# A conditioned residual block: small tables first, factors picked from PSUM by a mask, one embedding job

## What was changed

The T and S tables and the one-hot rows now lie in 16 rows instead of 64 with gaps, so nothing has to be cleared before their loads; the low half is made by a per-row factor (`tab_low`). The two small tables are the first loads, the short constants (`csts`) go by ScalarE's queue, and the loads of `csta` come later. All four T units have positions ahead of the decoding. The condition is repeated over the 32 output rows of a decoding product, so that each PSUM row of a quadrant holds the same 480 values; VectorE multiplies them by a mask of 16 segments (`own_seg`) and sums over the segments (`pick`), in place of ScalarE's copy and the transfer. The embedding is one job of 512 columns, its first three chunks ahead of the last two pieces. `cstb` and `V` are loaded earlier, the x rows in two pairs, the first of them directly behind the last piece, and the orders on VectorE, ScalarE and GpSimd follow this.

```diff
--- before.py
+++ after.py
...
@@ -71,8 +72,8 @@
 L_END = L_G + 2 * KC * M
-JOBS = ["G0", "G1", "G2", "G3", "maskA", "maskB", "G4", "CP0", "ulast", "VcT", "G5", "CP1", "G6", "CP2", "CP3", "VA",
-        "G7", "VB", "XV0", "XV1", "XV2", "XV3", "mlp1", "hT0", "hidT", "hT1", "part_mlp", "vec", "hT2",
+JOBS = ["G0", "G1", "G2", "G3", "G4", "maskA", "maskB", "G5", "G6", "CP0", "ulast", "VcT", "G7", "CP1", "CP2", "CP3",
+        "VA", "VB", "XU", "XV0", "XV1", "XV2", "XV3", "hT0", "mlp1", "hT1", "hidT", "part_mlp", "vec", "hT2",
         "vecT", "part_low", "hT3", "VW", "zT0", "zT1", "zT2", "zT3"]
...
@@ -325,60 +324,49 @@
                 return ((sp, xT_in[half], (xT[:, chunks, :], d["xT"][:, chunks, :])),
                         (sp, t_in[half], (raw_ts[T_][:, chunks, :], d["W1T"][:, chunks, :])))
-            first_x, first_t = load_half(0)
-            load(*first_x)
+            load(sp, idx_in, (idx_oh[0:TWICE, :], d["idx_oh"][0:TWICE]))
+            load(sp, tab_in, (tab[:, 0:D], d["tab"][:, 0:D]))
+            for more in load_half(0):
+                load(*more)
+            load(sp, late_tab_in, (tab[:, D:3 * D], d["tab"][:, D:3 * D]))
             load(sp, csta_in, (csta[:, :], d["csta"]))
-            load(*first_t)
-
-            sp.wait_ge(idx_zeroed, 1)
-            load(sp, idx_in, *[(idx_oh[q * Q:q * Q + CLASSES, :], d["idx_oh"][q * Q:q * Q + CLASSES]) for q in range(2)])
-            sp.wait_ge(tab_zeroed, 1)
-            load(sp, tab_in, (tab[0:CLASSES, :], d["tab"]), (tab[Q:Q + CLASSES, :], d["tab"]))
             for more in load_half(1):
                 load(*more)
-            sp.wait_ge(sel_zeroed, 1)
-            load(sp, sel_in, (sel[0:CLASSES, :, :], d["sel"]))
-            sp.wait_ge(cpb_zeroed, 1)
-            load(sp, cpb_in, *[(cpb_raw[q * Q:q * Q + CLASSES, :], d["cp_b"]) for q in range(2)])
+            load(sp, late_tab_in, (sel[0:TWICE, :, :], d["sel"]), (cpb_raw[:, :], d["cp_b"]))
             load_piece(0)
-            load(sp, V_in, (Vraw[0:Q, :], d["V"][0:Q]),
-                 (idx_oh[3 * Q:3 * Q + 2 * CLASSES, :], d["idx_oh"][3 * Q:3 * Q + 2 * CLASSES]))
+            load(sp, V_in, (Vraw[:, :], d["V"]), (idx_oh[3 * Q:P, :], d["idx_oh"][3 * Q:P]), (idxp[:, :], d["idxp"]))
             sp.wait_ge(zeroed, 6)
             load(sp, b1_in, (rest[CLASSES:CLASSES + 1, :], d["int_b1"]))
             load_piece(1)
             load(sp, s_in, (raw_ts[S_][:, :, :], d["W1S"]))
+            load(sp, cstb_in, (cstb[:, :], d["cstb"]))
             for j in range(2, PIECES):
                 load_piece(j)
-            load(sp, cstb_in, (cstb[:, :], d["cstb"]))
-            load(sp, V_in, (Vraw[Q:3 * Q, :], d["V"][Q:3 * Q]), (idxp[:, :], d["idxp"]))
+            sp.wait_ge(tabr_ready, 4)
+            sp.wait_ge(stk_oh, 1)
+            sp.wait_ge(ohr_ready, 1)
+            load(sp, x0_in[0], (x0[:, 0:2, :], d["x0"][:, 0:2, :]))
             sp.wait_ge(lop_lo, 1)
+            load(sp, mnr_in[MNR_ORDER[0]], (mnr[:, MNR_ORDER[0], :, :], d["mnr"][MNR_ORDER[0]]))
             sp.wait_ge(op_used, UNITS)
-            load(sp, mnr_in[MNR_ORDER[0]], (mnr[:, MNR_ORDER[0], :, :], d["mnr"][MNR_ORDER[0]]))
-            to_features(sp, KC - 1)
             load(sp, mnr_in[MNR_ORDER[1]], (mnr[:, MNR_ORDER[1], :, :], d["mnr"][MNR_ORDER[1]]))
             sp.wait_ge(vb_first, 1)
             load(sp, mnr_in[MNR_ORDER[2]], (mnr[:, MNR_ORDER[2], :, :], d["mnr"][MNR_ORDER[2]]))
-            sp.wait_ge(tabr_ready, 4)
-            sp.wait_ge(stk_oh, 1)
-            sp.wait_ge(ohr_ready, 1)
-            for t in range(2):
-                load(sp, x0_in[t], (x0[:, t, :], d["x0"][t]))
-            load(sp, mlp_in, (hid[:, :], d["mlp_b1"]), (vec, d["mlp_b2"]))
             wait_job(sp, "VB")
             load(sp, mnr_in[MNR_ORDER[3]], (mnr[:, MNR_ORDER[3], :, :], d["mnr"][MNR_ORDER[3]]))
+            load(sp, x0_in[1], (x0[:, 2:4, :], d["x0"][:, 2:4, :]))
             sp.wait_ge(dec_used, PIECES)
-            load(sp, ring_in[MLP1], (staged(MLP1)[:, 0:M, :], d["mlp_W1"]))
-            for t in range(2, TILES):
-                load(sp, x0_in[t], (x0[:, t, :], d["x0"][t]))
+            load(sp, ring_in[BLK_H], (staged(BLK_H), d["W1H"]))
+            sp.wait_ge(xop_lo, 2)
+            load(sp, mlp1_in, (mlp1_w[:, :, :], d["mlp_W1"]))
+            load(sp, mlp_in, (hid[:, :], d["mlp_b1"]), (vec, d["mlp_b2"]))
+            for m in range(2):
+                load(sp, mlp2_in[m], (mlp2_at[m][:, :, :], d["mlp_W2"][m]))
             sp.wait_ge(vab_ready, 2)
             for g in range(2):
                 load(sp, b1_in, (rest[g * QUADS:(g + 1) * QUADS, :], VAB[RANK::Q, g, :]))
-            load(sp, ring_in[BLK_H], (staged(BLK_H), d["W1H"]))
-            load(sp, ring_in[MLP2], (staged(MLP2), d["mlp_W2"][2]))
-            sp.wait_ge(xop_lo, 2)
-            load(sp, mlp2_in[0], (mlp2_at[0][:, :, :], d["mlp_W2"][0]))
-            load(sp, mlp2_in[1], (mlp2_at[1][:, :, :], d["mlp_W2"][1]))
-            sp.wait_ge(r1, 2)
+            wait_job(sp, "mlp1")
+            load(sp, mlp2_in[2], (mlp2_at[2][:, :, :], d["mlp_W2"][2]))
             load(sp, ring_in[BLK_W2], (staged(BLK_W2), d["W2"]))
             wait_job(sp, "CP3")
             load(sp, b2_in, (b2_raw[:, :], d["int_b2"]))
...
@@ -509,31 +489,31 @@
                 nc.scalar.activation(W1[:, X, HI, c, :], wx[:, c, :], ACT.Copy).then_inc(wx_hi[c], 1)
             a, b, c, e = MNR_ORDER
-            rows_of_p(0)
-            rows_of_p(1)
+            rows_of_p()
+            wx_first(a)
             wx_first(b)
             wx_high(a)
+            x_norm(0)
+            ts_scaled(0)
+            wx_high(b)
             wx_first(c)
-            wx_high(b)
-            wx_first(e)
-            wx_high(c)
-            x_norm(0)
-            wx_high(e)
-            ts_scaled(0)
             x_norm(1)
             ts_scaled(1)
+            wx_high(c)
+            wx_first(e)
+            wx_high(e)
             nc.scalar.activation(silu_warm[:, :], mhalf[:, :], ACT.Silu, bias=0.0)
             h_norm(0)
-            act.wait_ge(mlp1_sum, 1)
...
@@ -667,14 +650,14 @@
                 m, k = divmod(j, 2)
                 if k == 0 and m >= 2:
-                    pe.wait_ge(u_row, m - 1)
+                    pe.wait_ge(u_picked, m - 1)
                 for n, chunks in enumerate(piece_parts(j)):
                     if n == 0:
                         pe.wait_ge(ring_in[j % SLOTS], 16 * (j // SLOTS + 1))
                     else:
                         pe.wait_ge(dec_end_in, 16)
                     for c in range(KC)[chunks]:
-                        last = nc.tensor.matmul(UB[m % 2][c * Q:(c + 1) * Q, 0:BANK], cond[:, k, :], piece(j)[:, c, :],
+                        last = nc.tensor.matmul(UB[m % 2][c * Q:(c + 1) * Q, 0:BANK], cond_rep[:, k, :], piece(j)[:, c, :],
                                                 start=(k == 0), stop=(k == 1))
                 last.then_inc(dec_used, 1)
@@ -687,31 +670,48 @@
                                                 start=(k == 0), stop=(k == 1))
                 last.then_inc(job_ready, 1)
+            def embed(chunks):
+
+                pe.wait_ge(xop_lo, 2)
+                for c in chunks:
+                    pe.wait_ge(ust_ready, c + 1)
+                    for n, (u_part, x_part) in enumerate(PASSES):
+                        last = nc.tensor.matmul(XU[:, :], Uop[:, u_part, c, :], xop[:, x_part, c, :],
+                                                start=(c == 0 and n == 0), stop=(c == KC - 1 and n == 2))
+                if c == KC - 1:
+                    last.then_inc(job_ready, 1)
+
             def h_gain(t):
                 nc.tensor.matmul(claim(f"CP{t}")[:, :], OHr[:, t * P:(t + 1) * P], tabr[:, 2 * D:3 * D], start=True,
                                  stop=True).then_inc(job_ready, 1)
...
-            pe.wait_ge(zeroed, 3)
-            warm_up(4)
-            pe.wait_ge(csta_in, 16)
+            pe.wait_ge(zeroed, 1)
+            warm_up(5)
             pe.wait_ge(ohr_ready, 1)
             pe.wait_ge(tabr_ready, 2)
             gain(0)
             gain(1)
             warm_up(1)
             gain(2)
-            warm_up(3)
+            warm_up(8)
             unit_product(0)
+            gain(3)
+            unit_product(1)
+            gain(4)
+            unit_product(2)
+            masks()
+            pe.wait_ge(csta_in, 16)
             for m in range(MPIECES):
+                if m + 5 < UNITS:
+                    gain(m + 5)
                 if m + 3 < UNITS:
-                    gain(m + 3)
-                if m + 1 < UNITS:
-                    unit_product(m + 1)
-                if m == 0:
-                    masks()
+                    unit_product(m + 3)
+                if m == MPIECES - 1:
+                    XU = claim("XU")
+                    embed(range(KC - 1))
                 decode(2 * m)
                 for t in GAINS_AT.get(m, ()):
@@ -722,25 +722,13 @@
                 if m == 1:
```

(176 more changed lines are left out.)

243 lines of the change are left out of this document (122 added, 121 removed).

## The program it belongs to

```python
# layer 0: a weight of rank 30 that depends on the batch
U = (cond @ W_dec + b_dec).reshape(B, 513, 30)        # W_dec is 256 x 15390
param = einsum('bik,kj->bij', U, V)                   # V is 30 x 512
x = x + x @ param[:, :-1] + param[:, -1:]
# layer 1: six branches, each 512 wide, side by side
h = ln(ln(x, pw_g[path], pw_b[path]), cp_g[comp], cp_b[comp])
t = ln(x, tm_g[comp], tm_b[comp])
s = ln(x, ms_g[scale], ms_b[scale])
m, n, r = (x + mlp_ln(v) for v in (cond, cond_64, fside))   # one row per batch each
w = softmax(aw)
cat = concatenate([w[0]*h, w[1]*t, w[2]*m, w[3]*n, w[4]*r, w[5]*s], -1)
x = x + ln(silu(cat @ int_W1 + int_b1) @ int_W2 + int_b2, int_g, int_be)
```

## Baseline

| what | before |
|---|---|
| median of 3 runs | 157.23 us (155.57 to 157.91) |
| the profiled execution's time | 157.23 us |
| span of its slowest core (core 5) | 155.4 us |
| spans of all cores | 148.7 to 155.4 us |
| TensorE busy | 134.7 us (87%) |
| VectorE, ScalarE, GpSimd busy | 83.6, 55.7, 61.8 us |
| moved by the transfers | 34.05 MB, 219 GB/s over the span |

### Its profile

How to read it: one execution, slowest core, us unless ns; L and a number is a source line. 1 busy time by engine, 2 the same in 40 slices (tenths; PEclk the granted TensorE clock), 3 DMA queues, 4 the chain that set the end, 5 groups by cost and what they waited for, 6 DMA issues and landing times.

```text
span 155.4 us, 1926 instructions; the slowest of 8 cores (148.7 to 155.4 us)
## 1 busy us (share of the span) xinstructions
PE 134.7 (87%) x650; PEld 83.1 (53%) x650; DVE 83.6 (54%) x151; ACT 55.7 (36%) x87; POOL 61.8 (40%) x74
## 2 busy tenths in 40 slices
PE   6805999998999999999698969599999959999960
PEld 3202476455356654828534647387537247677750
DVE  5016976299250100052999595894257463456883
ACT  3014400663254321064531592485319311424100
POOL 4000940042141221039374782584401699602551
PEclk9995579999999999999999999857999986999998
DMA  4999999999999999845999999999810000000033
GB/s 124 149 190 382 358 332 330 328 342 332 343 328 329 342 324 320 249 122 151 299 281 276 317 344 345 337 333 331 189 57 0 0 0 0 2 4 0 28 123 119
DMA packets 8257, 34.05 MB, mean 219 GB/s; under 512 B 1604, under 2 KB 2124, under 8 KB 7480
## 3 DMA queue, kind: packets, MB, share of 16 engines
q1 hardware_dynamic: 7132, 31.53, 65.0%
q0 software_dynamic: 576, 2.10, 4.3%
q10 hardware_dynamic: 540, 0.31, 0.7%
HBM read 32.80 MB, written 1.05 MB: 218 GB/s over the span
## 4 chain that ended last, share of the span: by engine, by line
PE 60%; DMA 17%; DVE 10%; SPq 4%; issue 3%; ACT 2%; POOL 1%; DVEq 1%; POOLq 0%
PE bank L604 19%; DMA x<-in_x 12%; PE bank L677 8%; DMA tab<-in_tab 5%; PE bank L646 5%; PE bank L647 4%; PE bank L648 4%; PE bank L627 4%; SPq L274 4%; PE bank L635 2%; PE bank L834 2%; PE bank L832 2%; PE bank L869 2%; PE bank L793 2%; DVE h L1244 2%
## 5 line engine op out<-in xcount | busy, mean ns | idle before, releaser
L998 POOL TENSOR_TENSOR ops<-tt,ops 128x512 fp32r<-128x512 f32 x8 | 13.4, 1680 | 43.0 <-ACT ops L421 43.0
L604 PE MATMUL bank<-W,xop 128*128 128x512 f32 x48 | 14.8, 462 | 1.6 <-DVE W L1277 1.6
L677 PE MATMUL bank<-ring,csta 128*32 128x480 f32 x128 | 14.9, 573 | 0.0
L646 PE MATMUL bank<-W,ops 128*128 128x512 f32 x32 | 13.9, 436 | 0.0
L604 PEld LDWEIGHTS bank<-W,xop 128*128 128x128 f32 x48 | 10.4, 225 | 5.2 <-DVE W L1277 2.4
L627 PE MATMUL bank<-hidT 128*128 128x384 f32 x16 | 11.3, 877 | 1.5 <-POOL hidT L950 1.5
L647 PE MATMUL bank<-W,ops 128*128 128x512 f32 x32 | 12.6, 394 | 0.0
L648 PE MATMUL bank<-W,ops 128*128 128x512 f32 x32 | 12.5, 390 | 0.0
L604 PE MATMUL bank<-W,zop 128*128 128x512 f32 (+1 forms) x60 | 12.5, 357 | 0.0
L1182 DVE TENSOR_TENSOR Ust<-Uf,cstb 128x120 f32<-128x120 f32 x4 | 1.7, 422 | 18.1 <-DMA cstb<-in_cstb 14.3
L967 POOL TENSOR_SCALAR ve<-mv 128x1 f32<-128x1 f32 x12 | 3.4, 287 | 20.1 <-DVE mv L1218 18.3
(11 more groups left out here) (162 smaller groups left out, 253.3 us busy)
## 6 DMA issues: line engine op xcount, KB each, us to landing
ring<-in_W_dec SPq DMA_DIRECT2D x15, 960.0 KB, 10.9
mnr<-in_mnr SPq DMA_DIRECT2D x4, 768.0 KB, 6.9
xT<-in_xT SPq DMA_DIRECT2D x2, 512.0 KB, 7.3
raw<-in_W1T SPq DMA_DIRECT2D x2, 512.0 KB, 9.8
raw<-in_W1S SPq DMA_DIRECT2D x1, 1024.0 KB, 11.4
x<-in_x SPq DMA_DIRECT2D x4, 256.0 KB, 12.6
ring<-in_W1H SPq DMA_DIRECT2D x1, 1024.0 KB, 20.6
ring<-in_mlp_W SPq DMA_DIRECT2D x1, 1024.0 KB, 23.0
```

The source lines that it names most:

```text
L604: last = nc.tensor.matmul(dst[:, :], op(a, c), w[:, b, c, :], start=start and n == 0, stop=stop and n == len(order) - 1)
L646: nc.tensor.matmul(TS[t][:, :], part_of[HI], W1[:, blk, HI, c, :], start=(u == 0), stop=False)
L677: last = nc.tensor.matmul(UB[m % 2][c * Q:(c + 1) * Q, 0:BANK], cond[:, k, :], piece(j)[:, c, :], start=(k == 0), stop=(k == 1))
L998: nc.gpsimd.tensor_tensor(ops[:, u % 4, LO, :], tt[:, u % 2, :], ops[:, u % 4, HI, :].bitcast(F32), ALU.subtract).then_inc(op_lo, 1)
```

## A guess before measuring

TensorE was taken as the bound where the change acts, starting late. From 157.2 us, 6.5 for the earlier start and 2 for the next stage came off, 1 was added for the picks: 149.7 us, range 145.5 to 155.5.

## Timing with the edit

Run time went up by 6.7%.

The changed kernel is slower: 167.30 us, the median of 4 runs (165.66 to 167.45), against 157.57 us of the kernel before in the same comparison (155.57 to 158.72). The ratio is 1.0673, with a 95% interval of 1.0524 to 1.0822. The mean of the eight cores' spans rose from 151.9 to 163.2 us in the two profiled executions, and the shortest span of the kernel after, 161.7 us, is above the longest of before, 155.4 us. Ratios leave out executions in which the cores of one die ran at a lower clock, or that were well above a kernel's fastest, so they are not the quotients of the medians, and a kernel with too few others has none.

What follows compares the result with a forecast made beforehand.

Steps and rivals of the forecast that it cites:

- the first unit product begins 6.5 us sooner: At the kernel's start: memsets and long constants leave the front of the tables; first unit product at 14 to 15 us, not 21.01.
- the end of the decoding would move with it: Decoding, ending at 70.12 us before: its end should move with the earlier first unit product, estimated 6.5 us sooner.
- the x rows behind the last piece and the filled load gap: Stage after the decoding: filling 4.8 us of idle loads keeps the lead and loses perhaps 2 of 5.3 idle us.
- the stage behind it would cost nothing more: Between the third x product and the second layer: the forecast's sum has no term for this stretch.
- the picks would cost 1 us: VectorE's eight masked multiplies and eight reductions in the decoding: some 12 us, mostly hidden under matmuls, charged 1 us.
- The slower case that was named: Picks hold TensorE 1 to 1.5 us in each of eight pieces, mixed weights add 2 us: 161 us; slower, chance 0.07.

## Afterwards

### Why the prediction was wrong

**That the first unit product begins 6.5 us sooner, at 14 to 15 us: nearly right.** It began at 14.7 us on the mean of the eight cores and at 15.3 us on the slowest, 5.1 and 4.9 us sooner than in the kernel before. The stretch from 10 to 15 us also had the full clock, where before it had 0.61 of it.

**That the end of the decoding would move with it: the first step that failed.** It came 2.1 us later on the mean of the cores, and no sooner for equal work (0.1 us later), so the whole lead was lost. ScalarE copies the first half of the S block ahead of the two mask copies. On the slowest core the S block lands only at 28.07 us, the masks' banks stay full until then, and TensorE stops for 3.97 us before the sixth gain, at a point where it has nothing to do with S. After the stop the clock is at its lower level: the twelve matmuls of that unit come every 0.43 us and not every 0.23, about 2.4 us more. On that core the transfers also idle a quarter of the time from 30 to 40 us (share 0.76); on the other seven, with stops of 0.6 to 3.1 us, they don't (0.97 to 1.02). With nothing but the mask copies put first the stop was 0.59 us on every core, but the decoding ended only 2.8 us sooner on the slowest core and 1.4 us on the mean, and the time, 166.2 us, did not move beyond its uncertainty: on the slowest core TensorE then waited 1.62 us for VectorE, behind the first pick, and 1.81 us for pieces. A TensorE-bound stretch was taken to be ahead by as much as its start, while VectorE's program and the transfers, with a share of 1.00 from 30 to 60 us in the kernel before, were nearly as tight.

**That the x rows behind the last piece and the filled load gap would let the next stage keep its lead and lose 2 us less: the step that cost most.** The gap is filled, and the mixed weights' loads land later: on the slowest core they were issued from 62.5 us, sooner than before (66.8 us), but behind pieces and the first x rows, and took a median of 17.2 us to land instead of 6.9 us. The second pair of x rows landed at 93.5 us, no later than the last x rows of before (95.9 us). What is new is what stands behind them: VectorE's new order puts the third x tile ahead of the third chunk's last sum, so this chunk waits for those rows. ScalarE's order puts the x norms ahead of the third and fourth chunk. TensorE waited 3.61, 1.14 and 1.57 us between x products on the slowest core. On the mean of the cores its lag grew here from 0.6 to 6.8 us, and by 7.0 us for equal work.

**That the stage behind it would cost nothing more, as the forecast's sum has no term for it: the third step that failed.** Between the third x product and the second layer, in the H branch, TensorE lost another 4.6 us, 3.7 of them for equal work. The change puts a product of the mlp directly ahead of the second h tile's transposes. ScalarE's silu waits for that product, and in ScalarE's order selection rows and six gains follow (1.5 us) before it copies the h tile. In the kernel before that product stood ahead of the third x product, and ScalarE had been idle for 3.7 us when it copied the same tile (slowest core). So TensorE waits 1.59 us for that copy and later 0.84 us for the next one, on every core of every changed kernel and on none of the kernel before.

**The main cause** is the stage of the mixed weights: they come late to TensorE, by the order in which VectorE, ScalarE and GpSimd work on them. It takes 7.0 of the 16.4 us that the change loses behind its lead of 5.1 us; 5.2 us are lost during the decoding, 0.5 us between it and the first x product and 3.7 us in the H branch. With nothing but the three engines' order in this stage put back, nearly as it was before, the third x product ended 8.2 us sooner on the mean of the cores and TensorE's waits between these products fell from 6.7 to 2.8 us. The kernel took 163.3 us, against 166.2 us with the mask copies alone put first (on the same chip) and 167.3 us of the changed kernel (on another). So about 3 to 4 of the 10 us are shown by a run. The time gained less than the stage, because 3.5 us went back behind it, on the slowest core as a wait of 3.27 us for the first h tile and 1.6 us for a fourth x product at a lower clock. With the mask copies first as well, the mean over the cores was 157.1 us, 6.7 us above the kernel before on the same chip (150.4 us), where the change had cost 11.3 us. There the third x product ended 3.0 us sooner than in the kernel before (whose trace is from the other chip), and the first product of the second layer started 5.2 us later. So what remains lies in the H branch and at its start, and not in the mixed weights. That is read from the traces; no run put the H branch's order or the loads' order back, and how the rest splits between them stays open.

**That the picks would cost 1 us: not settled.** Some 12 us of VectorE's work were forecast for them, and 13.9 us were measured (0.66 us a multiply and 1.08 us a sum, eight of each). The changed kernel's TensorE has one wait of 0.71 us behind a pick and the class columns, and none for a factor. Every pick done twice cost 7 us, so there is hardly room for more, but the single picks' own share wasn't measured. The Trainium skill, VectorE: DVE Perf Modes, section "The perf-mode tier table", lists `tensor_reduce` and `tensor_tensor` on 32-bit data at the same lowest rate. By that the sum and the multiply over the same 480 columns would take about the same; the trace has 1.08 and 0.66 us, and the measurement decides.

**The slower case that was named,** with the picks holding TensorE back in each piece and the mixed weights adding 2 us, was priced at 161 us. Its second half was right in kind, and too small: 7.0 us and not 2. Its first half, 1 to 1.5 us in each of eight pieces, isn't what the trace shows: TensorE waits behind one pick. With the mask copies first such a wait did appear behind the first pick, 0.7 to 1.6 us, but not in each piece. That the earlier start is lost came true, by another mechanism.

### What to carry to other kernels

An engine's program in order couples work that has no data in common: before a copy that waits for a large load goes ahead of short ones, ask who waits for the banks that the short ones free. The same holds for a silu that waits for a product and is put ahead of a copy that TensorE needs. A lead at the start is worth only as much as the tightest later resource lets through, so check the loads' landing times and the other engines' orders at every later stage before it is added to the sum. Where a stage starts with a chain over several engines, as the mixed weights do here, put its loads and its steps ahead of everything that only a later stage needs. And compare two traces over all cores: the slowest core of one kernel can owe its place to a stretch that the other cores don't have, and then hides a loss of the other kernel.

### What the runs showed of the hardware

A pause of TensorE can cost more than its length, as its clock may fall behind it. After the 3.97 us stop matmuls of 512 columns came every 0.43 us until about 38 us, and the granted clock of 30 to 40 us was 0.70, between the levels of 2.4 and 1.2 GHz. The same shows after the 3.61 us wait in the x stage (nine products in 3.78 us, granted clock 0.83 from 90 to 100 us) and, with the order of the mixed weights put back, after the 3.27 us wait for the first h tile (4.61 us for twelve products that otherwise take 3.04). The Trainium skill, TensorE: Matmul & The Clock Gate, section "The HAM clock gate (the 'warmup' mystery)", says that an idle array falls to 1.2 GHz and a busy one runs at 2.4 GHz. These traces agree: 0.43 us is nearly twice 0.23 us.

The same short pause does not cost the same on every core. In the changed kernel each core waits 1.9 us for the fourth h tile. On three of the eight the stretch around it, from the low-rank mlp product to the second layer, takes 15.1 us, and on the other five 13.5 us. The granted clock from the third x product to the second layer is 0.91 on the three and 0.95 on the five.

A removed wait was rarely worth its length. The mask copies put first took away 3.4 us of waiting and the half clock behind it on the slowest core, and the decoding ended 2.8 us sooner. The mixed weights' order gave 8.2 us at the end of their stage and 4.7 us at the start of the second layer, on the mean of the cores and with 1.5 us between the two chips.
